# Two down projections in one run, in two alternating PSUM banks, in a ternary convolution with a mixture-of-experts block behind it (8 cores)

## The chip, the cores and the metric

The kernel runs on all 8 cores of one Trainium2 chip. Each core takes 4 of the 32 images; there are no transfers between cores. The time of a run is that of the slowest core, in device microseconds, and the metric is the median of such runs.

## The reference, cut to what matters

```python
# x: (32, 64, 56, 56) float32; conv: 64 -> 64 channels, 3x3, padding 1, weights ternary, x quantised per channel
ws = max(mean(|w|), 1e-6);  dqw = clip(round(w / ws), -1, 1) * ws
xs = 127 / max over all images |x|;  dqx = clip(round(x * xs), -128, 127) / xs
x = conv(dqx, dqw) + bias
# mixture of experts on tokens t = group_norm(x), 32 groups, 64 channels; E = 8, I = 128, top 2
probs = softmax(t @ Wg);  topw, topi = top_k(probs, 2);  gates = topw / sum(topw), scattered over E
h = silu(t @ w1 + b1) * (t @ w3 + b3)            # per expert
ye = h @ w2 + b2                                  # the down projection, per expert
out = x + sum_e gates_e * ye_e + shared expert(t)
```

Every token goes through all 8 experts and the shared one; the gates are zero for six of them.

## The kernel before, in words

An image lies in SBUF as 128 partitions (64 channels for the even rows, 64 for the odd rows) by 1568 positions, cut into 4 tiles of 392. The first 117 us are a prologue: all 32 images are read once for the maxima, then images 0 and 1 are convolved. Then come four passes p = 0 to 3 (one per image), each of 36 steps k: steps 0 to 3 are the shared expert on the four tiles, the others one routed expert on one tile. While pass p runs, VectorE, ScalarE and GpSimd also prepare image p+1 (group norm, tokens, routing; "preparing pass": p = 0 to 2), and quantise image p+2, which is convolved at the end of pass p (p = 0, 1).

One step on each engine:
- TensorE (`body`, L1217): the high half of the up product of step k-1 (`up_u_high`, 2 matmuls), the gate product of step k (`up_g`, 4), the low half of the up product of step k (`up_u_low`, 2), then the small products that fall into this step, then `down` of step k-2 (L1202). All of these up products are issued by one helper line, L1172, with 128 columns of weights and 392 tokens. A down product (L1213) is two fp32 matmuls of 64 columns of weights side by side in the array, one for each row parity; the trace shows each as two, so four per down.
- ScalarE: `silu` of step k (L648, 128x784), the copies of small products (L558, L566), `expert_out` of step k-2 (L660, bias added, PSUM to a ring of 12 buffers), now and then a token half (L590) or a rounding (L605).
- VectorE: `hidden` of step k (L950: (up + bias) x silu, 128x784, PSUM to a ring of 4), then one or more `mix` (L974: expert output times gate row), the links of the top-2 and gate chain (L883 to L926), the norm (L855 `xn`), the low token halves (L864 `t_low`) and quantising (L796).
- GpSimd: the mixes of the even experts (L509, from pass 1 on) and all adds into the accumulators (L520).

Three PSUM slots of two banks each hold the gate and the up product of a step in turn: the gate product of step k takes slot 2k mod 3 and the up product slot (2k+1) mod 3. So the gate product of step k+2 writes the slot from which `hidden` of step k reads, and the up product of step k+1 the slot from which `silu` of step k reads. There are two more banks: `ye`, in which every down product lands (only the last but one of the kernel goes to `aux`), and `aux`, in which the small products land (group mean and variance, route, logits, gate rows).

The order is written out by hand: constants `AT_...` name the step of each piece of preparation, `FIRST_...` those of pass 0, and `mix_at(p, k)` the step in which expert output k is mixed. `DOWN_LAG = 2`, `LAG = 3`. The waits around the change:

```python
pe.wait_ge(h_done, STEPS * p + k - 1)      # up_g of step k: hidden of step k-2 has read the slot
pe.wait_ge(s_done, STEPS * p + k)          # up_u_low of step k: silu of step k-1 has read the slot
pe.wait_ge(ye_read, kk)                    # down of step k: expert_out of step k-1 has read ye
```

## Time and profile before

| | us |
|---|---|
| median of 3 runs | 519.2 (517.95 to 519.48) |
| the profiled execution | 521.3 |
| span of its slowest core (core 1) | 519.7 |
| spans of all cores | 516.2 to 519.7 |
| PE busy | 414.8 (80%) |
| DVE (VectorE) busy | 360.5 (69%) |
| ACT (ScalarE) busy | 256.4 (49%) |
| POOL (GpSimd) busy | 218.7 (42%) |

The times in the rows of the trace are us from the start of the span of core 1. A matmul's recorded length is modelled and overlaps the next one's, so the pace of TensorE is read from start to start. The brackets behind a row of the timeline hold the idle time of the engine before it and what ended it.

### The profile page before, as it was taken

Reading aid. Unit: us, or ns where it says so; the run is one execution under the profiler, and the core shown is the slowest. Engines: PE = TensorE matmul, PEld = TensorE weight load, DVE = VectorE, ACT = ScalarE, POOL = GpSimd, SP = SyncE. Lnnn points to the kernel's source line nnn. Section 1 sums busy time; section 2 is a strip of 40 time slices with the busy share of each in tenths; the row PEclk is TensorE's granted clock in tenths of the full one; section 3 lists DMA queues with packets and bytes.
Section 4 is the critical chain, followed back from the end, with each engine's and each line's share of the span. In section 5 each row is a group of like instructions: output and inputs, shape, how many; then the busy total and the mean of one; then the engine's idle time right before and its main releaser. Section 6 shows DMA issues by size and latency. Waiting matters only on the chain.

```text
span 519.7 us, 8139 instructions; the slowest of 8 cores (516.2 to 519.7 us)
## 1 busy us (share of the span) xinstructions
PE 414.8 (80%) x2112; PEld 284.8 (55%) x2112; DVE 360.5 (69%) x490; ACT 256.4 (49%) x357; POOL 218.7 (42%) x202
## 2 busy tenths in 40 slices
PE   0000000989999999899999999999999999999995
PEld 0000000979666655587667666866666656666662
DVE  1678867637689789876786878458858775555555
ACT  0010000237685655535766664468566665666663
POOL 4000000210130369670466695406656862465552
PEclk9999999999999999999999999999999999999998
DMA  7999999440004726548006430570134108204500
...
DMA packets 12717, 62.27 MB, mean 120 GB/s; under 512 B 2816, under 2 KB 5248, under 8 KB 10496
## 3 DMA queue, kind: packets, MB, share of 16 engines
...
q8 instruction: 19, 0.31, 0.3%
...
## 4 chain that ended last, share of the span: by engine, by line
PE 59%; DMA 17%; DVE 11%; issue 6%; ACT 2%; POOL 1%; SPq 1%; DVEq 1%; POOLq 0%; ACTq 0%
PE slot L1172 35%; PE ye L1213 18%; DMA amring<-in_x 13%; PE slot L1046 4%; DVE prod L974 3%; DVE h L950 2%; DMA q_oth<-q_own 2%; DVE amall L719 2%; DMA amring<-gates_d 2%; PE aux L1107 1%; ACT s L648 1%; POOL acc L520 1%; ACT mstage L660 1%; DVE mstage L950 0%; DMA gates_d<-gT 0%
## 5 line engine op out<-in xcount | busy, mean ns | idle before, releaser
L1172 PE MATMUL slot<-toka,mw 128*128 128x392 f32 x576 | 212.9, 370 | 5.1 <-DVE h L950 3.7
L1172 PE MATMUL slot<-tokb,mw 128*128 128x392 f32 x576 | 196.1, 341 | 0.0
L648 ACT ACTIVATE s<-slot,b_sb 128x784 f32<-128x784 f32 x144 | 131.8, 916 | 91.7 <-PE slot L1172 91.5
L950 DVE SCALAR_TENSOR_TENSOR h<-slot,b_sb,s 128x784 f32<-128x784 f32 x108 | 111.6, 1034 | 73.6 <-PE slot L1172 56.7
L1172 PEld LDWEIGHTS slot<-toka,mw 128*128 128x128 f32 x576 | 107.9, 187 | 94.5 <-issue 93.9
L520 POOL TENSOR_TENSOR acc<-acc,prod 128x392 f32<-128x392 f32 x80 | 87.9, 1099 | 125.6 <-DVE prod L974 122.9
L1172 PEld LDWEIGHTS slot<-tokb,mw 128*128 128x128 f32 x576 | 108.4, 188 | 0.0
L1213 PE MATMUL ye<-h,w_sb 128*64 128x392 f32 x428 | 94.0, 518 | 0.3 <-ACT mstage L660 0.3
L660 ACT ACTIVATE ye<-ye,b_sb 128x392 f32<-128x392 f32 x108 | 63.7, 590 | 27.6 <-PE ye L1213 26.9
L719 DVE TENSOR_REDUCE amall<-amring 128x1 f32<-128x1568 f32 x28 | 49.6, 1784 | 18.2 <-DMA amring<-in_x 18.0
L950 DVE SCALAR_TENSOR_TENSOR mstage<-slot,b_sb,s 128x784 f32<-128x784 f32 x36 | 37.2, 1033 | 24.3 <-PE slot L1172 22.5
L520 POOL TENSOR_TENSOR acc<-acc,pprod 128x392 f32<-128x392 f32 x44 | 47.0, 1069 | 9.0 <-POOL pprod L509 9.0
L1141 PE MATMUL ye<-half_sb 128*128 128x128 f32 x78 | 11.5, 319 | 45.5 <-DVE amall L757 45.5
L481 POOL TENSOR_TENSOR mw<-mstage,mw 128x2304 fp32r<-128x2304 f32 x1 | 5.3, 5287 | 94.0 <-ACT mw L629 94.0
L974 DVE TENSOR_TENSOR prod<-ye,amring 128x392 f32<-128x392 f32 x63 | 39.1, 630 | 4.0 <-POOL acc L520 1.1
L1141 PEld LDWEIGHTS ye<-half_sb 128*128 128x128 f32 x78 | 11.3, 234 | 45.6 <-issue 45.6
L1136 PE MATMUL aux<-wsum,half_sb 128*128 128x1 f32 x2 | 0.6, 348 | 44.7 <-DVE wsum L739 44.7
L605 ACT ACTIVATE q_own<-qtmp,magic_sb 128x784 fp32r<-128x784 f32 x8 | 7.4, 947 | 56.8 <-DVE qtmp L796 50.9
L1213 PEld LDWEIGHTS ye<-h,w_sb 128*64 128x64 f32 x428 | 21.2, 134 | 25.6 <-issue 25.3
L1213 PE MATMUL ye<-mstage,w_sb 128*64 128x392 f32 x144 | 31.7, 517 | 1.3 <-ACT mstage L660 1.3
L660 ACT ACTIVATE mstage<-ye,b_sb 128x392 f32<-128x392 f32 x35 | 20.6, 589 | 20.1 <-PE ye L1213 19.6
L509 POOL TENSOR_TENSOR pprod<-ye,amring 128x392 f32<-128x392 f32 x29 | 30.5, 1051 | 0.0
(117 smaller groups left out, 347.2 us busy)
## 6 DMA issues: line engine op xcount, KB each, us to landing
...
```

Of the source, the lines that this page charges most:

```text
L509: pool.tensor_tensor(pprod[:], ye_sb[k % YE_RING][:], gb[t % 2][:, e - 1, :], ALU.mult).then_inc(mixed_p, 1)
L520: pool.tensor_tensor(acc[t][:], acc[t][:], product(p, k)[:], ALU.add).then_inc(acc_done, 1)
L605: act.activation(q_own[:, rows, 1:1 + W], qtmp[:].rearrange("p (j w) -> p j w", w=W)[:, rows], ACT.Identity, bias=magic_sb[:, 0:1]).then_i ...
L648: act.activation(s_sb[k % 2][:], g_slot(k)[:, :, 0:TN], ACT.Silu, bias=b13_sb[:, expert_of(k), 0:1]).then_inc(s_done, 1)
L660: act.activation(ye_sb[k % YE_RING][:], y_bank(p, k)[:, 0:TN], ACT.Identity, bias=b2_sb[:, expert_of(k):expert_of(k) + 1]).then_inc(ye_rea ...
L719: dve.tensor_reduce(amall[:, i * AM_RING + j + 1:i * AM_RING + j + 2], amring[:, j, :], AX.X, ALU.max, apply_absolute_value=True).then_inc ...
L950: dve.scalar_tensor_tensor(h_sb[k % H_RING][:], u_slot(k)[:, :, 0:TN], b13_sb[:, expert_of(k), 1:2], s_sb[k % 2][:], ALU.add, ALU.mult).th ...
L974: dve.tensor_tensor(product(p, k)[:], ye_sb[k % YE_RING][:], gb[t % 2][:, e - 1, :], ALU.mult).then_inc(mixed_v, 1)
L1046: ins = pe.matmul(conv_out[t], cw[:, k, hl, dx].rearrange("p a c -> p (a c)"), (q_own, q_oth)[k][:, t * TR:(t + 1) * TR, dx:dx + W], start ...
L1141: pe.matmul(ye[:, 0:P], half_sb[:], half_sb[:], start=True, stop=True)
L1172: ins = pe.matmul(out[:, a, 0:TN], mw[:, expert_of(k), w, part, :], tok[par][a][:, tokens(k)], start=start, stop=not start)
L1213: ins = pe.matmul(y_bank(p, k)[a * C:(a + 1) * C, 0:TN], w2_sb[:, expert_of(k), :], h_sb[k % H_RING][:, a, :], start=True, stop=True)
```

## The change

`ye` and `aux` become two banks `ye[0]` and `ye[1]`; the down product of step k lands in `ye[k % 2]`. From step 14 of pass 0 on (`batched`), even steps make no down product and odd steps k make those of k-3 and k-2, one straight after the other, ahead of the small products. Until then there is one per step, as before. A small product of step k lands in the bank `ye[(k + 1) % 2]`, and so waits for the read of the down product before it there; a down product waits for the reads of all small products ahead of it in the order. ScalarE's two `expert_out` of an odd step come behind its other work of the step.

The preparation is put into even steps for VectorE (mean, variance, xn, top-2, gates, quantising, route, logits) and, for ScalarE's token halves and rounding, into odd ones. The low token halves are made in four pieces of 784 columns instead of eight of 392. Mixes are put off to the next even step.

```diff
-AT_AGGR, AT_MEAN, AT_DEV, AT_VAR, AT_RSTD, AT_APPLY = 1, 3, 4, 6, 5, (7, 8)
-AT_HIGH, AT_LOW = (8, 9, 10, 11), (9, 10, 11, 12, 13, 13, 14, 15)
-AT_QUANT, AT_ROUND, AT_ROUTE, AT_LOGITS = (16, 17), (18, 19), 17, 18
-AT_TOP, AT_EXP = (19, 20, 20, 21, 22, 23, 23, 24, 25, 26, 27, 28), 25
-AT_GATES = 30, 31, 31, 32, 32, 33, 34, 34
+BATCH_FROM = 14
+AT_AGGR, AT_MEAN, AT_DEV, AT_VAR, AT_RSTD, AT_APPLY = 2, 4, 4, 6, 6, (8, 8)
+AT_HIGH, AT_LOW = (9, 11, 13, 15), (10, 12, 14, 16)
+AT_QUANT, AT_ROUND, AT_ROUTE, AT_LOGITS = (18, 20), (19, 21), 18, 20
+AT_TOP, AT_EXP = (22, 22, 22, 24, 24, 24, 26, 26, 28, 28, 28, 30), 27
+AT_GATES = 32, 32, 32, 32, 34, 34, 34, 34
...
-FIRST_APPLY, FIRST_HIGH, FIRST_LOW = (7, 8), (8, 9, 10, 11), (9, 10, 11, 12, 13, 13, 14, 15)
-FIRST_SHARED, FIRST_MIX, FIRST_EXP = 13, 17, 17
+FIRST_APPLY, FIRST_HIGH, FIRST_LOW = (8, 8), (9, 10, 11, 12), (10, 11, 12, 14)
+FIRST_SHARED, FIRST_MIX, FIRST_EXP = 13, 17, 19
...
+AUX_AT = {(0, "weights"): (-1, 0), (0, "mean"): (-1, 1), (0, "var"): (-1, 2), (0, "route"): (0, FIRST_ROUTE),
+          (0, "logits"): (0, FIRST_LOGITS), (0, "gates"): (0, FIRST_GT)}
+for _n in range(1, N_IMG):
+    AUX_AT |= {(_n, "mean"): (_n - 1, AT_MEAN), (_n, "var"): (_n - 1, AT_VAR), (_n, "route"): (_n - 1, AT_ROUTE),
+               (_n, "logits"): (_n - 1, AT_LOGITS), (_n, "gates"): (_n - 1, STEPS)}
+AUX_ORDER = sorted(AUX_AT, key=AUX_AT.get)
+def aux_before(p, k):
+    return sum(at < (p, k) for at in AUX_AT.values())
...
 def mix_at(p, k):
+    at = k + LAG
     if p == 0:
-        return FIRST_SHARED + k // 2 if k < TILES else max(k + LAG, FIRST_MIX + (k - TILES) * SLOPE // 8)
-    return k + LAG
+        at = FIRST_SHARED + k // 2 if k < TILES else max(k + LAG, FIRST_MIX + (k - TILES) * SLOPE // 8)
+    return at + at % 2 if p or at > BATCH_FROM else at
+def batched(p, k):
+    return p > 0 or k >= BATCH_FROM
+def downs(p, k):
+    if batched(p, k):
+        return [m for m in (k - 3, k - 2) if m >= 0] if k % 2 else []
+    return [k - 2] if k >= 2 else []
...
-        ye = ctx.enter_context(nc.psum_tensor("ye", [P, 512], F32))
-        aux = ctx.enter_context(nc.psum_tensor("aux", [P, 512], F32))
+        ye = [ctx.enter_context(nc.psum_tensor(f"ye_{i}", [P, 512], F32)) for i in range(2)]
+        def aux(n, what):
+            p, k = AUX_AT[n, what]
+            return ye[1 if p < 0 else (k + 1) % 2]
...
                 for k in range(STEPS):
                     silu(p, k)
+                    if not batched(p, k):
+                        for m in downs(p, k):
+                            expert_out(p, m)
...
-                    if k >= DOWN_LAG:
-                        expert_out(p, k - DOWN_LAG)
...
+                    if batched(p, k):
+                        for m in downs(p, k):
+                            expert_out(p, m)
...
             def aux_free(n, what):
                 pe.wait_ge(aux_read, aux_use(n, what))
+                p, k = AUX_AT[n, what]
+                if STEPS * p + k > 2:
+                    pe.wait_ge(ye_read, STEPS * p + k - 2)
...
-            def down(p, k):
+            def down(p, k, at):
                 kk = STEPS * p + k
                 pe.wait_ge(h_done, kk + 1)
-                if y_bank(p, k) is aux:
-                    pe.wait_ge(aux_read, len(AUX_ORDER) - 1)
-                elif kk:
-                    pe.wait_ge(ye_read, kk)
+                pe.wait_ge(aux_read, aux_before(p, at))
+                if kk > 1:
+                    pe.wait_ge(ye_read, kk - 1)
...
                     up_g(p, k, par, prep)
                     up_u_low(p, k, par, prep)
+                    for m in downs(p, k):
+                        down(p, m, k)
...
-                    if k >= DOWN_LAG:
-                        down(p, k - DOWN_LAG)
...
-                down(p, STEPS - 2)
+                down(p, STEPS - 2, STEPS)
...
-                down(p, STEPS - 1)
+                down(p, STEPS - 1, STEPS + 1)
```

## Rows read from the trace of the kernel before

**Rows 1.** The page: its head, and TensorE's line of the slices (tenths busy).
```profile
span 519.7 us, 8139 instructions; the slowest of 8 cores (516.2 to 519.7 us)
...
PE   0000000989999999899999999999999999999995
```
**Rows 2.** Busy times by stretch: end of pass 0, pass 1, pass 3.
```profile
core 1: us, PE busy (x) PEld busy (x) DVE busy (x) ACT busy (x) POOL busy (x), PEclk, DMA share, GB/s
198.00:220.00 22.00, 19.41 (x91) 10.87 (x89) 19.52 (x26) 11.47 (x15) 17.43 (x16) 1.00 0.57 131
...
232.00:321.00 89.00, 88.19 (x442) 58.51 (x442) 67.77 (x94) 58.89 (x81) 52.14 (x47) 1.00 0.37 91
...
426.00:511.00 85.00, 84.74 (x421) 55.13 (x419) 45.66 (x55) 52.44 (x70) 45.03 (x45) 1.00 0.38 90
```
**Rows 3.** Timeline of TensorE: first up product of step 19, last of pass 0.
```profile
172.77 0.44 PE L1172 MATMUL slot<-toka,mw 128*128 128x392 f32 x1
...
219.97 0.45 PE L1172 MATMUL slot<-toka,mw 128*128 128x392 f32 x1
```
**Rows 4.** Timeline of one step in pass 1, all engines.
```profile
300.58 0.34 PE L1172 MATMUL slot<-tokb,mw 128*128 128x392 f32 x1
300.85 0.20 PEld L1213 LDWEIGHTS ye<-h,w_sb 128*64 128x64 f32 x4 [0.26 <-issue]
300.86 0.88 PE L1213 MATMUL ye<-h,w_sb 128*64 128x392 f32 x4
301.24 0.50 PE L1213 MATMUL ye<-h,w_sb 128*64 128x392 f32 x2
301.66 0.45 PE L1172 MATMUL slot<-toka,mw 128*128 128x392 f32 x1
301.95 0.34 PE L1172 MATMUL slot<-tokb,mw 128*128 128x392 f32 x1
...
302.53 1.04 DVE L950 SCALAR_TENSOR_TENSOR mstage<-slot,b_sb,s 128x784 f32<-128x784 f32 x1 [0.60 <-PE slot L1172]
302.66 0.34 PE L1172 MATMUL slot<-tokb,mw 128*128 128x392 f32 x1
...
303.15 0.92 ACT L648 ACTIVATE s<-slot,b_sb 128x784 f32<-128x784 f32 x1 [0.66 <-PE slot L1172]
303.28 0.55 PE L1213 MATMUL ye<-h,w_sb 128*64 128x392 f32 x2
```
**Rows 5.** Timeline near the end of pass 0, where TensorE waits for VectorE.
```profile
216.74 1.03 DVE L950 SCALAR_TENSOR_TENSOR h<-slot,b_sb,s 128x784 f32<-128x784 f32 x1 [0.31 <-DVE gr L920]
217.69 0.56 DVE L974 TENSOR_TENSOR prod<-ye,amring 128x392 f32<-128x392 f32 x1
217.92 0.42 PE L1172 MATMUL slot<-toka,mw 128*128 128x392 f32 x1 [1.12 <-DVE h L950]
...
218.17 0.34 PE L1172 MATMUL slot<-tokb,mw 128*128 128x392 f32 x1
```
**Rows 6.** Timeline of VectorE in step 11 of pass 0.
```profile
155.25 0.42 DVE L922 TENSOR_TENSOR gt<-gt,gr 98x256 f32<-98x256 f32 x1
155.77 0.30 DVE L924 CAST gt_hi<-gt 98x256 fp32r<-98x256 f32 x1
```
**Rows 7.** VectorE by line in pass 1: groups, and single lines (ns min/median/max).
```profile
L887 DVE TENSOR_TENSOR eq<-eq,rev_sb 98x256 f32<-98x256 f32 x1 | 1.1, 1131 | 0.1
...
L864 DVE SCALAR_TENSOR_TENSOR toka<-xn,gnb_sb,toka x4: 620/621/1449, 257.5 to 270.4; 64x392 fp32r<-64x392 f32 x4
...
L855 DVE TENSOR_SCALAR xn<-x,gmean,gain x2: 674/980/1285, 252.7 to 254.8; 128x784 f32<-128x784 f32 x2
```
**Rows 8.** Timeline of TensorE in step 16 of pass 1.
```profile
270.51 0.42 PE L1172 MATMUL slot<-toka,mw 128*128 128x392 f32 x1 [0.42 <-DVE h L950]
```
**Rows 9.** VectorE by line and shape, 176 to 220 us: the mixes.
```profile
L974 DVE TENSOR_TENSOR prod<-ye,amring 128x392 f32<-128x392 f32 x14 | 10.4, 762 | 0.6 <-DVE lg L893 0.3 <-DVE eq L885 0.3
```
**Rows 10.** Timeline of TensorE between passes 2 and 3.
```profile
421.76 0.45 PE L1172 MATMUL slot<-toka,mw 128*128 128x392 f32 x1
...
424.58 0.88 PE L1213 MATMUL ye<-mstage,w_sb 128*64 128x392 f32 x4 [0.37 <-ACT mstage L660]
```

More of the change, by code:

```diff
@@ L82 @@
 H_RING = 4
-DOWN_LAG = 2
 WARM_CONV, WARM_NORM = 31, 8
@@ L95, in expert_of @@
     return 0 if k < TILES else (k - TILES) % E + 1
-AUX_PREP = ["mean", "var", "route", "logits", "gates"]
-AUX_ORDER = [(0, "weights")] + [(n, what) for n in range(N_IMG) for what in AUX_PREP] + [(N_IMG, "tail")]
-AUX_ORDER.remove((0, "gates"))
-AUX_ORDER.insert(AUX_ORDER.index((1, "var")) + 1, (0, "gates"))
+AUX_AT = {(0, "weights"): (-1, 0), (0, "mean"): (-1, 1), (0, "var"): (-1, 2), (0, "route"): (0, FIRST_ROUTE),
[6 more added lines that the diff above has]
+    return sum(at < (p, k) for at in AUX_AT.values())
 def aux_use(n, what):
@@ L678, in body @@
                         logits(0)
+                    if p == 0 and k == FIRST_GT:
+                        gate_rows(0)
                     if prep and k == AT_MEAN:
@@ L1020, in body @@
                         small(n, k, True)
[L1021 to L1026 removed]
+                    for j in range(NH):
+                        if prep and at_apply[j] == k:
+                            apply(n, npar, j)
+                    if prep and k in at_low:
+                        t_low(n, npar, at_low.index(k) // 2, at_low.index(k) % 2)
                     if ahead and k in AT_QUANT:
@@ L1090, in group_mean @@
                 pe.wait_ge(mean_done, n + 1)
-                pe.matmul(aux[:, 0:1], group_sb[:], mv[:, 0:1], start=True, stop=True).then_inc(aux_done, 1)
+                pe.matmul(aux(n, "mean")[:, 0:1], group_sb[:], mv[:, 0:1], start=True, stop=True).then_inc(aux_done, 1)
             def group_var(n):
@@ L1116, in logits @@
                 for b in range(TB):
-                    ins = pe.matmul(aux[0:RB, b * GRP * E:(b + 1) * GRP * E], lgT[:, b * RB:(b + 1) * RB], fold_sb[:],
-                                    start=True, stop=True)
+                    ins = pe.matmul(aux(n, "logits")[0:RB, b * GRP * E:(b + 1) * GRP * E],
+                                    lgT[:, b * RB:(b + 1) * RB], fold_sb[:], start=True, stop=True)
                 ins.then_inc(aux_done, 1)
@@ L1227, in body @@
                         logits(0)
+                    if p == 0 and k == FIRST_GT:
+                        gate_rows(0)
                     if prep and k == AT_MEAN:
```

64 lines of the change are left out of this document (25 added, 39 removed).

## The prediction

> **What bounds the kernel now.** I read the page's head first: the cores lie within 3.5 us of each other, so the slowest one speaks for all; its slices show TensorE at 9 tenths or more in nearly every slice from 117 us to the end [rows 1]. The busy times by stretch then say who sets the pace of each pass: PE 88.2 of 89 us in pass 1 beside VectorE's 67.8, 84.7 of 85 in pass 3, at a full granted clock, so there is no clock to win back; only the end of pass 0 has PE idle (2.6 of 22 us), with VectorE at 19.5 [rows 2]. So a microsecond less of TensorE's own order counts in passes 1 to 3 (pass 2 looks like pass 1), and pass 0 from step 19 is VectorE's: 47.2 us from its first up product at 172.77 to the pass's last at 219.97 [rows 3], for 17 steps of 2.44, which would be 41.5.
>
> **One step, on TensorE.** In the timeline of one step [rows 4] matmuls of the up products start every 0.178 us (301.95 to 302.66 are four), eight per step. The last one ahead of a down starts at 300.58, the down at 300.86 (0.28, not 0.18), the down's second pair of half-width matmuls at 301.24 (0.38 after the first), the next up at 301.66 (0.42 later) and the second up at 301.95 (0.29, not 0.18). So a step is 8 x 0.178 = 1.42 for the ups, and 0.10 (way in) + 0.38 + 0.42 + 0.11 (way out) = 1.02 for a down: 2.44, and this length repeats in nearly all steps of passes 1 to 3.
>
> **Part 1, two downs in one run.** A run of two has the way in and the way out once. The first pair took 0.55 and the later pair 0.50 [rows 4]: the first pays about 0.05 for weights that weren't loaded ahead, so a pair inside a run should cost 0.38 - 0.05 = 0.33. Two downs back to back stand nowhere in this trace. Bounds for the second one: 2 x 0.33 = 0.66 below, a full 1.02 above; I take 0.66, as inside one down all four weight loads are over in 0.20 us, far ahead of the later pair [rows 4], and nothing sets the second down apart from that. Gain 0.36 per run. Runs: odd steps 3 to 35 in passes 1 to 3, 17 each, and 15 to 35 in pass 0, 11: 62 in all, 22.3 us gross (62 x 0.36).
>
> **Part 2, what the empty step uncovers.** Between an up product of an even step and the next odd one there is now no down, and the gate product of step k+2 writes the slot that VectorE's hidden product of step k must have read (k odd). Clock from the first up behind the downs (301.66 = 0). The second up starts at 0.29 and ends step k's up product; VectorE starts 0.58 later (301.95 to 302.53), at 0.87, and takes 1.04 [rows 4]: 1.91. From its end to TensorE's start is 0.15 (216.74 + 1.03 to 217.92), and the first matmul after such a wait is followed at 0.25, not 0.18 (217.92, 218.17) [rows 5]. So the gate product may start at 2.06. By itself TensorE would be there 9 matmuls after 0.29, at 1.89. Stall 0.17, weights not loaded ahead 0.07: 0.24 handed back per run. A pair of steps is then 2.06 + 0.25 + 3 x 0.178 = 2.84 for the low up product, 3.02 + 0.27 = 3.29 for the downs, + 0.38 + 0.33 + 0.33 + 0.42 = 4.75, against 4.87. In passes 1 to 3, 17 x 0.24 = 4.1 each. Where route (1.42) and logits (0.66) lie between, the stall is covered, and mean and variance cover 0.1 each: 0.7 less in passes 1 and 2 (3.4), 0.5 less in pass 0 (11 x 0.24 - 0.5 = 2.1).
>
> **Part 3, VectorE's work in even steps.** Within the pair, ScalarE's silu of the even step starts 0.49 after the fourth gate matmul (302.66 to 303.15) and takes 0.92 [rows 4]: 1.00 + 0.49 + 0.92 = 2.41, so the even hidden product starts near 2.45. It blocks VectorE for 0.95 (216.74 to 217.69) [rows 5], to 3.40. The next odd hidden product is due at 4.75 + 0.87 = 5.62. So 2.2 us hold whatever an even step adds, and the excess goes straight onto TensorE, since the odd product is now the one that it waits for. Prices: a mix 0.47 (its 0.56 less the 0.09 in which the next may start, as for the hidden product); a link of the top-2 chain 0.42, with 0.31 before a hidden product or a mix that follows it (at 216.74) [rows 5] and 0.10 before another link (155.25 + 0.42 to 155.77) [rows 6]. Per preparing pass: step 8, mix, gain and two xn of 0.98 on the mean [rows 7], 2.7; step 22, three links and a mix, 2.5, or 3.2 if its last one takes 1.13 as L887 did [rows 7], say 2.8; step 24 the same with plain links, 2.4; step 28 with two mixes, 2.9; step 32, four gate links and a mix, 2.3 to 3.0, say 2.7. Excess 0.5, 0.6, 0.1 (a pair just held up leaves the next more room), 0.7, 0.5: 2.4 per pass. Token halves of 784 columns in steps 10 to 16 (a piece of 392 took 0.62 at the median, 1.45 at the worst [rows 7]; doubled without the fixed part some 1.1 to 1.7) plus a mix fit, as do the quantising steps. In return the VectorE stall of pass 1 at 270.51 goes (0.42 idle, plus 0.17 in which the matmul before is drawn longer than the spacing) [rows 8]; for pass 2 I take half.
>
> Pass 0: even steps 18 to 34 carry 3, 3, 1, 3, 3, 1, 3, 3 and 1 mixes at 0.76 busy (0.67 apart) [rows 9] beside quantising, top-2 and gates. 3.3, 3.3, 3.3, 4.4, 3.1, 2.8, 3.2 and 4.0 us for steps 18 to 32 exceed the room by 6.3 in all, in place of today's 5.7 from step 19 and some 0.3 ahead of it [rows 3]: +0.3. The mixes left over behind the last step are seven on VectorE as before. Steps 10 and 11 there come ahead of the runs but get token pieces twice as long beside the gates of image 0, whose links are short there (0.30 to 0.42) [rows 6]: about 2.3 and 2.45 us plus 0.95 each, 1.8 more than two steps of 2.44 hold. Today's reader comes 1.89 + 1.02 - 2.06 = 0.85 after it could, and that slack swallows part: +1.0.
>
> **Part 4, the banks.** Small products in the idle bank need ScalarE's read of the down of the step before, which comes ahead of the silu that starts at 1.49; nothing waits. One place differs: at a pass's end the last down shares its bank with the gate rows, so it waits for ScalarE's copy of them. In passes 0 and 1 a convolution lies between and hides it. From pass 2 to 3 nothing does: the gates end some 1.1 to 2.1 after 421.76, and gate rows, copy and handoffs come to about 1.4, so the last down starts 2.5 to 3.5 after it instead of 2.82 (424.58) [rows 10]; it also waits for its hidden product (1.04 + 0.15 behind the gates) and then never starts below 2.82: +0.5. At the very end VectorE's chain of four mixes and four adds behind the last hidden product is the same: 0.
>
> **Sum.** Pass 0: -4.0 + 2.1 + 0.3 + 1.0 = -0.6. Pass 1: -6.1 + 3.4 + 2.4 - 0.6 = -0.9. Pass 2: -6.1 + 3.4 + 2.4 - 0.3 + 0.5 = -0.1. Pass 3: -6.1 + 4.1 = -2.0. Together -3.6: the profiled execution goes from 521.3 to 517.7, and the median of the runs shown, 2.1 lower (519.2), to 515.6. A measurement of this kernel tells about 0.3% (1.6 us) from no change.
>
> **Rivals.**
> A, the handoff is no wait: if VectorE's odd hidden product came 0.17 sooner and its even work fitted, 14 us more stay: about 502. Against it, the 0.58, 1.04 and 0.15 are the same in every step that I looked at. Chance 0.08.
> B, slower: VectorE's even work grows. It is now a block behind the hidden product, and GpSimd's adds start as soon as the first mix of that block is done. A link took 0.42 or 1.13, a token piece 0.62 or 1.45, xn 0.67 or 1.29 [rows 6, 7]. If each preparing pass has six such meetings more than I counted (0.7 each), passes 1 and 2 give back 8 us and pass 0 some 3: 515.6 + 11 = 526.6; half of it, 521. It decides from the point where the excess per preparing pass is over 4.5 instead of 2.4 us. The Trainium skill (SBUF — State Buffer, section "SBUF: two separate sides") says that a VectorE operation with two operands in SBUF and a GpSimd operation lock each other out for the whole instruction; by that rule every such meeting costs up to the rest of an add, and the long rows above agree. Chance 0.20.
> C, no difference: the second down pays for its weights again, 0.05 in its first pair (62 x 0.05 = 3.1 us, 518.7) or in both (6.2 us, 521.8); around 520. The Trainium skill (TensorE: Matmul & The Clock Gate, section "The mechanism") says weight loads overlap running matmuls only between different row groups, which would make every pair pay, this rival's upper end; the rows don't agree, as all four loads of a down end while its first pair runs [rows 4]. Chance 0.15.
> D, the run doesn't do what it says: the second down costs all of 1.02. Then the gross is nil: 515.6 + 22.3 = 538. Chance 0.02.
>
> **Numbers.** My forecast, 511 to 518.5, has 0.55. Faster: forecast 0.55 + A 0.08 = 0.63, less a little for its upper edge, 0.61. Same: most of C and that edge, 0.17. Slower: B without its near edge, D and the upper end of C, 0.22. The range leaves out A and the far half of B and D: 509 to 523.
>
> **What would show it.** Right: down runs of eight matmuls 1.46 us from first start to next up; step pairs of 4.75 in pass 3; each odd step's first gate matmul after a wait on L950's counterpart of about 0.17; longer waits at steps 9, 23, 29 and 33 of passes 1 and 2; pass 3 at 83.9 us. Wrong: pairs of 4.52 (A), mixes and chain steps of over 1 us on the mean (B), pairs of matmuls 0.38 apart inside a run (C).

## The result, and the profile after

The change makes the kernel slower: 534.66 us median of 4 runs (534.01 to 536.07) against 518.65 for the kernel before on the same chip, ratio 1.0303, 95% interval 1.0285 to 1.0321. The forecast was 515.6. The profiled execution took 534.63 us, its slowest core (core 6) 533.1.

First the page's head and two of its slice lines, which answer to [rows 1]: each digit stands for 13.3 us, and TensorE's busy tenths now have a dent in the 14th to 17th (173 to 227 us, the second half of pass 0). The granted clock has one as well in the 14th to 16th, which the kernel before did not have.

```profile
span 533.1 us, 8262 instructions; the slowest of 8 cores (528.8 to 533.1 us)
...
PE   0000002999999679699999997999999979999994
...
PEclk9999999999999888999999999999999999999998
```

Then busy times by stretch, as in [rows 2] (us, PE, PEld, DVE, ACT, POOL busy, granted clock, DMA share, GB/s): pass 0, 1, 2 and 3, and 3.4 us inside pass 0.

```profile
121.00:228.00 107.00, 93.61 (x466) 64.35 (x464) 79.69 (x114) 59.18 (x84) 40.09 (x33) 0.95 0.32 73
240.00:334.00 94.00, 87.43 (x446) 60.32 (x445) 64.90 (x91) 58.80 (x82) 52.56 (x46) 0.98 0.35 85
345.00:437.00 92.00, 86.09 (x448) 60.66 (x447) 61.53 (x84) 56.89 (x79) 48.48 (x42) 1.00 0.32 71
440.00:525.00 85.00, 84.68 (x430) 57.66 (x428) 45.70 (x56) 53.48 (x71) 47.04 (x47) 1.00 0.39 90
...
177.00:180.40 3.40, 3.35 (x14) 3.38 (x15) 0.78 (x1) 0.92 (x2) 0.00 (x0) 0.50 0.00 0
```

The reader is to see that VectorE is not busier than before in pass 1 (64.9 us, where it was 67.8 [rows 2]) and TensorE yet idle for 6.6 of 94 us: what was lost is placement, not work. In pass 0 about 10 us ran at the half clock, which is a granted clock of 0.50, the 1.2 GHz level: three stretches of 3.4 us, from 177.0, 187.2 and 200.9 on (the rounded mean of 0.95 agrees: 0.05 x 107 x 2 = 10.7).

A pass's length is the time from its first up product to its last, read from the timeline as in [rows 3]. The medians over the eight cores, with the kernels of the experiments (the ratio is to the kernel before on the same chip; "between" is the time from pass 2 to 3, "tail" from the last up product to the end; the two other gaps are 11.8 to 12.9 us everywhere, except where the text says so). In experiment 1 the four runs took 539.1 to 546.4 us, and in the longest, which is its profile, cores 2 and 3 had a granted clock of 0.81 for 159 us: its ratio says only that it isn't faster than the kernel after, and its passes are read from the medians.

| kernel | ratio (95% interval) | pass 0 | 1 | 2 | 3 | between | tail |
|---|---|---|---|---|---|---|---|
| before | 1 | 96.0 | 89.0 | 88.8 | 85.9 | 3.6 | 8.4 |
| after | 1.0303 (1.0285 to 1.0321) | 106.1 | 92.9 | 91.1 | 83.6 | 3.7 | 9.0 |
| 1 no runs | 1.0424 (1.0357 to 1.0492) | 104.2 | 93.2 | 94.3 | 85.9 | 4.0 | 9.2 |
| 2 runs from pass 1 on | 1.0124 (1.0084 to 1.0164) | 97.2 | 92.9 | 91.1 | 83.6 | 3.7 | 9.0 |
| 3 exponentials early | 1.0268 (1.0221 to 1.0315) | 109.1 | 89.7 | 89.4 | 84.0 | 4.2 | 9.0 |
| 4 fill | 1.0297 (1.0260 to 1.0335) | 108.1 | 91.8 | 91.1 | 83.6 | 3.7 | 9.0 |
| 5 run in pass 3 only | 0.9959 (0.9947 to 0.9972) | 96.1 | 89.0 | 88.8 | 83.6 | 3.6 | 9.2 |
| 6 spread | 1.0101 (1.0084 to 1.0119) | 98.0 | 88.3 | 88.0 | 85.2 | 6.2 | 9.0 |
| 7 pass 0's mixes as before | 1.0187 (1.0172 to 1.0202) | 100.0 | 93.3 | 91.1 | 83.6 | 3.7 | 9.0 |
| 8 outputs first | 1.0196 (1.0178 to 1.0214) | 102.3 | 91.1 | 92.6 | 83.6 | 3.9 | 9.0 |
| 9 repaired | 0.9955 (0.9940 to 0.9971) | 98.2 | 86.2 | 86.6 | 84.0 | 4.0 | 9.0 |
| 10 mixes last | 1.0295 (1.0271 to 1.0319) | 106.8 | 92.7 | 91.8 | 83.6 | 3.7 | 9.0 |
| 11 repaired in all passes | 0.9885 (0.9869 to 0.9900) | 96.4 | 86.2 | 86.6 | 84.0 | 4.0 | 9.0 |
| 12 mixes of pass 0 bunched | 1.0145 (1.0129 to 1.0162) | 100.9 | 89.0 | 88.8 | 85.9 | 3.6 | 8.4 |

So the change gave back 2.3 us in pass 3 and cost 10.1, 3.9 and 2.3 in passes 0, 1 and 2, and 0.6 in the tail. With 0.1 between passes 2 and 3 these make 14.7 of the 16.0 us; the other 1.3 were not located. The 3.9 of pass 1 holds a stretch at the half clock near its end on six of the eight cores (92.8 to 93.4 us); the two without it took 91.8.

The pairs of steps (first up product to first up product, medians) say where pass 0 lost its time: the eight pairs of steps 20 to 35 took 53.9 us, before 44.3. It lies in three of them: steps 20 and 21 (10.2 for 4.9), 26 and 27 (8.7 for 5.2), 32 and 33 (7.6 for 5.9).

**The run itself, in pass 3.** The timeline of TensorE and VectorE, one odd and one even step:

```profile
481.28 0.44 PE L1192 MATMUL slot<-toka,mw 128*128 128x392 f32 x1
...
482.15 1.03 DVE L967 SCALAR_TENSOR_TENSOR h<-slot,b_sb,s 128x784 f32<-128x784 f32 x1 [1.54 <-PE slot L1192]
...
483.33 0.41 PE L1192 MATMUL slot<-toka,mw 128*128 128x392 f32 x1
...
483.58 0.34 PE L1192 MATMUL slot<-tokb,mw 128*128 128x392 f32 x1
...
484.55 1.21 PE L1231 MATMUL ye<-h,w_sb 128*64 128x392 f32 x6
484.93 0.14 PEld L1231 LDWEIGHTS ye<-h,w_sb 128*64 128x64 f32 x2 [0.19 <-issue]
485.26 0.14 PEld L1231 LDWEIGHTS ye<-h,w_sb 128*64 128x64 f32 x2 [0.18 <-issue]
```

From 481.28 the hidden product starts at 0.87 and ends at 1.90, and TensorE resumes at 2.05 with 0.25 to the next matmul: Part 2's chain (0.87, 1.91, 2.06), within 0.01. Weight loads inside the run come 0.33 apart, each while the pair before it runs. In this pass the 16 pairs of steps from step 4 on take 4.74 to 4.77.

**Where TensorE stands idle.** The list of waits, where the kernel before had 3.7 us in the first row:

```profile
PE slot L1192 <- DVE h L967: 16.9, 16, 3.0
DVE den L929 <- POOL ew L505: 5.3, 2, 2.6
PE slot L1192 <- DVE mstage L967: 4.6, 7, 2.1
PE ye L1137 <- ACT yes L672: 3.6, 2, 3.1
```

Waits for VectorE come to 21.5 us. They and the other waits of the list stand in three kinds of places.

*A burst of mixes in pass 0 (step 24).* First VectorE, then GpSimd, then TensorE:

```profile
193.36 1.03 DVE L967 SCALAR_TENSOR_TENSOR h<-slot,b_sb,s 128x784 f32<-128x784 f32 x1 [0.68 <-ACT s L660]
194.31 0.41 DVE L906 TENSOR_REDUCE mx<-eq 98x32 f32<-98x256 f32 x1
194.82 0.42 DVE L908 TENSOR_TENSOR oh<-eq,mx 98x256 f32<-98x256 f32 x1
195.56 2.36 DVE L991 TENSOR_TENSOR prod<-yes,amring 128x392 f32<-128x392 f32 x3 [0.31 <-DVE oh L908]
197.84 1.23 DVE L910 SCALAR_TENSOR_TENSOR lg<-oh,lg 98x256 f32<-98x256 f32 x1
199.38 1.98 DVE L967 SCALAR_TENSOR_TENSOR h<-slot,b_sb,s 128x784 f32<-128x784 f32 x2 [0.31 <-DVE lg L910]
...
196.27 3.67 POOL L532 TENSOR_TENSOR acc<-acc,prod 128x392 f32<-128x392 f32 x3 [2.87 <-DVE prod L991]
...
200.56 0.42 PE L1192 MATMUL slot<-toka,mw 128*128 128x392 f32 x1 [2.98 <-DVE h L967]
200.82 0.49 PE L1192 MATMUL slot<-tokb,mw 128*128 128x392 f32 x1
201.11 0.53 PE L1192 MATMUL slot<-toka,mw 128*128 128x392 f32 x1
```

GpSimd starts adding 0.15 after the first mix is done, and with three products ready it adds three times without a pause (196.27 to 199.94). Three mixes take 2.36 us where they would take 0.56 + 2 x 0.48 = 1.52, and the link behind them 1.23 instead of 0.42: the third mix and the link start while an add runs. From one hidden product to the next VectorE takes 6.0 us; TensorE stands idle for 2.98, and then its matmuls start 0.29 and more apart instead of 0.18, at the half clock.

*The logits of pass 0 (step 20).* ScalarE and TensorE:

```profile
173.23 1.39 DVE L812 TENSOR_SCALAR qtmp<-xin,xs 128x784 f32<-128x784 f32 x1
...
174.83 0.95 ACT L617 ACTIVATE q_own<-qtmp,magic_sb 128x784 fp32r<-128x784 f32 x1 [3.28 <-DVE qtmp L812]
175.69 1.04 ACT L672 ACTIVATE yes<-ye,b_sb 128x392 f32<-128x392 f32 x2
176.62 0.91 ACT L660 ACTIVATE s<-slot,b_sb 128x784 f32<-128x784 f32 x1
...
177.05 1.56 PE L1137 MATMUL ye<-fold_sb,lgT 128*98 128x64 f32 x8 [3.11 <-ACT yes L672]
```

The logits land in the bank that holds a down product of step 19. ScalarE reads that behind its rounding of step 19, the rounding waits for VectorE's quantising, and that stands behind three mixes. Then come 3.4 us at a granted clock of 0.50.

*The gates of pass 1 (step 32).* VectorE, then GpSimd, then TensorE:

```profile
322.66 1.03 DVE L967 SCALAR_TENSOR_TENSOR h<-slot,b_sb,s 128x784 f32<-128x784 f32 x1 [0.18 <-ACT s L660]
326.33 0.18 DVE L929 TENSOR_SCALAR den<-ew 98x32 f32<-98x32 f32 x1 [2.64 <-POOL ew L505]
...
323.60 1.02 POOL L532 TENSOR_TENSOR acc<-acc,prod 128x392 f32<-128x392 f32 x1
324.57 1.65 POOL L505 TENSOR_TENSOR ew<-e_sb,dl 98x8 f32<-98x8 f32 x1
...
329.57 0.41 PE L1192 MATMUL slot<-toka,mw 128*128 128x392 f32 x1 [2.21 <-DVE h L967]
```

The fourth of GpSimd's exponentials is written behind an add, so the denominator waits 2.64 us for it, with the mix and the next hidden product queued behind that wait on VectorE.

### The profile page after: what moved, and what is told of

It is laid out like the page before. It is cut to its first block, busy times and chain, and to the rows that moved or that the text cites. A ratio compares the mean times of both kernels' runs of the same rounds, so it can differ in the third digit from the quotient of the medians.

```text
span 533.1 us, 8262 instructions; the slowest of 8 cores (528.8 to 533.1 us)
## 1 busy us (share of the span) xinstructions
PE 409.3 (77%) x2112; PEld 293.6 (55%) x2112; DVE 354.9 (67%) x479; ACT 254.8 (48%) x357; POOL 221.7 (42%) x201
## 4 chain that ended last, share of the span: by engine, by line
PE 61%; DVE 14%; DMA 14%; issue 6%; ACT 3%; DVEq 1%; SPq 0%; ACTq 0%
PE slot L1192 34%; PE ye L1231 17%; DMA amring<-in_x 13%; PE slot L1062 6%; DVE prod L991 3%; DVE h L967 3%; DVE amall L735 2%; ACT s L660 2%; PE ye L1161 2%; DVE mstage L967 1%; PE ye L1127 1%; DMA q_oth<-q_own 1%; DVE xn L871 1%; PE ye L1137 1%; ACT yes L672 1%
## 5 line engine op out<-in xcount | busy, mean ns | idle before, releaser
L1192 PE MATMUL slot<-toka,mw 128*128 128x392 f32 x576 | 210.6, 366 | 22.6 <-DVE h L967 16.9
L532 POOL TENSOR_TENSOR acc<-acc,prod 128x392 f32<-128x392 f32 x81 | 93.5, 1154 | 139.9 <-DVE prod L991 136.6
L1231 PE MATMUL ye<-h,w_sb 128*64 128x392 f32 x432 | 91.1, 527 | 0.0
L672 ACT ACTIVATE yes<-ye,b_sb 128x392 f32<-128x392 f32 x108 | 62.5, 586 | 19.8 <-PE ye L1231 16.9
L991 DVE TENSOR_TENSOR prod<-yes,amring 128x392 f32<-128x392 f32 x67 | 45.1, 695 | 5.8 <-POOL acc L532 1.1
L532 POOL TENSOR_TENSOR acc<-acc,pprod 128x392 f32<-128x392 f32 x43 | 44.5, 1034 | 8.8 <-POOL pprod L521 8.8
L1161 PE MATMUL ye<-half_sb 128*128 128x128 f32 x78 | 11.8, 325 | 44.9 <-DVE amall L773 44.9
L493 POOL TENSOR_TENSOR mw<-mstage,mw 128x2304 fp32r<-128x2304 f32 x1 | 5.3, 5327 | 92.6 <-ACT mw L641 92.6
L1231 PEld LDWEIGHTS ye<-h,w_sb 128*64 128x64 f32 x432 | 25.2, 140 | 33.4 <-issue 33.4
L1231 PE MATMUL ye<-mstage,w_sb 128*64 128x392 f32 x144 | 30.2, 497 | 1.7 <-ACT gT L570 0.8
L499 POOL TENSOR_TENSOR rstd<-gvar,mhalf_sb 128x1 f32<-128x1 f32 x4 | 2.2, 558 | 62.5 <-ACT gvar L578 62.5
```

What stands on the lines that cost most here:

```text
L532: pool.tensor_tensor(acc[t][:], acc[t][:], product(p, k)[:], ALU.add).then_inc(acc_done, 1)
L672: act.activation(ye_sb[k % YE_RING][:], ye[k % 2][:, 0:TN], ACT.Identity, bias=b2_sb[:, expert_of(k):expert_of(k) + 1]).then_inc(ye_read, 1)
L991: dve.tensor_tensor(product(p, k)[:], ye_sb[k % YE_RING][:], gb[t % 2][:, e - 1, :], ALU.mult).then_inc(mixed_v, 1)
L1161: pe.matmul(ye[0][:, 0:P], half_sb[:], half_sb[:], start=True, stop=True)
L1192: ins = pe.matmul(out[:, a, 0:TN], mw[:, expert_of(k), w, part, :], tok[par][a][:, tokens(k)], start=start, stop=not start)
L1231: ins = pe.matmul(ye[k % 2][a * C:(a + 1) * C, 0:TN], w2_sb[:, expert_of(k), :], h_sb[k % H_RING][:, a, :], start=True, stop=True)
```

## The experiments

**1. The runs taken out.**

```diff
 def batched(p, k):
-    return p > 0 or k >= BATCH_FROM
+    return False
```


> Changed kernel with no run of two downs anywhere (one down per step in all passes), the rest of the change kept: the two banks, the preparation and the mixes in even steps. Theory 1 (the run makes VectorE's odd hidden product the thing that TensorE waits for, so that the preparation heaped on even steps, harmless by itself, is paid in full): 519 to 524 us, that is 10 to 15 us under the changed kernel, with pass 3 back at 85.9 us and passes 1 and 2 within 1.5 us of those of before. Theory 2 (the new places of mixes and preparation cost by themselves, through GpSimd's adds and exps that come too late): 530 us or more, with the same long steps 11, 31 and 35 in passes 1 and 2.

Measured: 1.0424, passes 104.2 / 93.2 / 94.3 / 85.9. The first of the theories fell. The loss is there without any run. By the medians the runs by themselves are worth 2.3 us in pass 3, 3.2 in pass 2, little in pass 1, and cost 1.9 in pass 0. But a stretch at the half clock fell now in the one kernel, now in the other. Cores that had none in the pass took 92.8 here and 91.8 in the kernel after in pass 1, 93.1 and 91.1 in pass 2: the runs are worth 1.0 and 2.0 there.

**2. Pass 0 without runs and with its mixes not put off.**

```diff
-BATCH_FROM = 14
+BATCH_FROM = 36
```


> Changed kernel with runs only from pass 1 on; in pass 0 one down per step and the mixes where they were before, but its preparation of image 1 still in even steps. Theory 1 (most of the loss is pass 0, where three mixes in one even step hold up VectorE, TensorE stands for 3 us at a time and its granted clock falls to half for stretches of 3.4 us): pass 0 goes from 107.7 us back to 97 to 99, the total to 524 to 526 us, no half-clock stretch left in pass 0. Theory 2 (pass 0 is slow because of the preparation's places, not of the runs and the rounded mixes): pass 0 stays above 104 us and the total above 531.

Measured: 1.0124, pass 0 at 97.2 (8.9 us less), passes 2 and 3 unchanged. What is left of pass 0's loss, 1.2 us, belongs to the preparation moved there.

**3. The exponentials two steps earlier.**

```diff
-AT_TOP, AT_EXP = (22, 22, 22, 24, 24, 24, 26, 26, 28, 28, 28, 30), 27
+AT_TOP, AT_EXP = (22, 22, 22, 24, 24, 24, 26, 26, 28, 28, 28, 30), 25
...
-FIRST_SHARED, FIRST_MIX, FIRST_EXP = 13, 17, 19
+FIRST_SHARED, FIRST_MIX, FIRST_EXP = 13, 17, 17
```


> Changed kernel with GpSimd's exps two loop steps earlier (25 as before instead of 27, and 17 instead of 19 in pass 0). Theory 1 (the 2.6 us that VectorE waits for the last exp at step 32 is what holds up steps 31 to 35): the wait for ew goes, step 35 of pass 1 falls from 6.95 to under 4.5 us, of pass 2 from 5.44 to under 4.0, total 528 to 531 us (4 to 6 us less, the half-clock stretch at the end of pass 1 among it). Theory 2 (VectorE's even step 32 is too long by its own operations): no wait for ew either, but steps 33 and 35 keep their excess and the total stays within 1.5 us of 534.7.

Measured: 1.0268; pass 1 at 89.7 (3.2 less), pass 2 at 89.4 (1.7 less), pass 0 3 us longer. The row "DVE den <- POOL ew" (5.3 us) is gone from the list of waits. Of the 3.2, 1.1 is the stretch at the half clock, which no core has in pass 1 now; against the cores without it the step is worth 2.1. The constant also says which two mixes of even experts VectorE makes in GpSimd's place, so one mix of VectorE moved with it, from step 30 to 26; its share was not separated. In pass 0, whose constant moved too, the earlier exponentials meet more mixes; and there is one more stretch of 3.4 us at the half clock (13.7 us in all, 10.2 in the kernel after); which of them costs the 3 us was not taken apart.

**4. TensorE kept busy through the pauses.** Ten matmuls of constants ahead of a gate product that waits: four places in pass 0, one each in passes 1 and 2.

```diff
+                    if (p, k) in ((0, 23), (0, 27), (0, 33), (0, 35), (1, 35), (2, 35)):
+                        fill(p, k, 10)
                     up_g(p, k, par, prep)
```


> Changed kernel with ten small matmuls of constants into an idle bank just ahead of the gate products that wait longest: steps 23, 27, 33 and 35 of pass 0 and step 35 of passes 1 and 2. They fall into time in which TensorE stands still. Theory 1 (the granted clock falls to half because TensorE stood still for 2 to 3 us, and the half-clock matmuls behind it are part of the loss): the half-clock stretches at 201 and 331 us go, total 530 to 532 us (each such stretch costs up to 1.7 us). Theory 2 (the clock falls for another reason, or its loss hides in waits for VectorE anyway): total within 1 us of 534.7 or above it by the fillers' own time.

Measured: 1.0297, no change. Pass 1 gets 1.1 us shorter (its step 35 goes from 6.95 to 5.44), pass 0 2.0 longer: there the time at half clock shrinks (10.2 to 5.1 us), and step 27 from 7.78 to 6.26, but step 29 grows from 3.23 to 4.62, and step 23 on the median from 4.2 to 6.7. In step 23 the filling is itself in the way: on core 2 it waits 0.86 us for a read of ScalarE, takes 2.2, and VectorE then waits 1.89 for the product behind it. So the fallen clock cost 1.1 us in pass 1; what it cost in pass 0 this experiment can't say (experiments 7 and 12 can).

**5. Only the structure, in pass 3 of the kernel before.** Nothing is prepared there, so Parts 1 and 2 stand alone. Odd downs of that pass go to the other bank, its mixes to even steps.

```diff
-            return aux if (p, k) == (N_IMG - 1, STEPS - 2) else ye
+            return aux if p == N_IMG - 1 and k % 2 else ye
...
+def downs(p, k):
+    if p == N_IMG - 1:
+        return [m for m in (k - 3, k - 2) if m >= 0] if k % 2 else []
+    return [k - DOWN_LAG] if k >= DOWN_LAG else []
...
-    return k + LAG
+    return k + LAG + (k + LAG) % 2 if p == N_IMG - 1 else k + LAG
```


> Kernel before with the runs of two downs in pass 3 alone (the pass that prepares nothing), its mixes in even steps, odd downs in the bank of the small products, and nothing else changed. Theory 1 (the run itself saves what the rows say, 0.36 per pair less 0.24 for the wait that it uncovers, and only the rest of the change costs): pass 3 goes from 85.9 to 83.7 us, the tail gives back up to 0.6, passes 0 to 2 stay at 96.1, 89.0 and 88.8; total 517.3 to 518.3 against 519.5 (ratio 0.997). Theory 2 (the gain of pass 3 in the changed kernel came from elsewhere): pass 3 at 85.9, no difference.

Measured: 517.91 against 520.23, 0.9959; pass 3 at 83.6 instead of 85.9, the tail 0.8 longer. The tail's share is one mix. In the kernel after, VectorE's first mix behind the last hidden product meets an add of GpSimd and takes 1.37 instead of 0.56:

```profile
525.85 1.02 POOL L532 TENSOR_TENSOR acc<-acc,pprod 128x392 f32<-128x392 f32 x1 [0.20 <-POOL pprod L521]
...
525.92 1.37 DVE L991 TENSOR_TENSOR prod<-yes,amring 128x392 f32<-128x392 f32 x1
527.22 0.55 DVE L991 TENSOR_TENSOR prod<-mstage,amring 128x392 f32<-128x392 f32 x1
```

**6. The links spread, about one per step, and the exponentials early.** Experiment 2, and:

```diff
-AT_AGGR, AT_MEAN, AT_DEV, AT_VAR, AT_RSTD, AT_APPLY = 2, 4, 4, 6, 6, (8, 8)
+AT_AGGR, AT_MEAN, AT_DEV, AT_VAR, AT_RSTD, AT_APPLY = 2, 4, 4, 6, 6, (8, 9)
...
-AT_TOP, AT_EXP = (22, 22, 22, 24, 24, 24, 26, 26, 28, 28, 28, 30), 27
+AT_TOP, AT_EXP = (21, 22, 22, 23, 24, 24, 25, 26, 27, 28, 29, 30), 25
-AT_GATES = 32, 32, 32, 32, 34, 34, 34, 34
+AT_GATES = 31, 32, 32, 33, 33, 34, 34, 35
```


> Changed kernel with runs from pass 1 on, GpSimd's exps at loop step 25, and the top-2 and gate links spread one per step (21, 22, 22, 23, 24, 24, 25 to 30; 31, 32, 32, 33, 33, 34, 34, 35), the second xn in step 9; the small products stay in even steps. Odd steps get the short links, since the even hidden product that follows them has 1.7 us to spare. Theory 1 (what the preparation costs is its heaping behind the even hidden product plus the late exps): passes 1 and 2 go from 92.8 and 91.1 to 86 to 87.5, pass 0 is 96 to 97, pass 3 83.7; total 513 to 516, faster than before. Theory 2 (a run leaves VectorE no room for a preparing pass at all): passes 1 and 2 stay above 88.9 and the total above 519.

Measured: 1.0101; passes 1 and 2 at 88.3 and 88.0, 4.6 and 3.1 less than in experiment 2. The exponentials are early here too, and they alone gave 3.2 and 1.7 (experiment 3), so the spreading is worth 1.4 in each. But the last gate link, in step 35, is too late: 13.9 us behind pass 0 instead of 12.1, 6.2 between passes 2 and 3 instead of 3.7, and pass 3 takes 1.6 more. Most of it is lost again.

**7. Pass 0's mixes where they were, its runs kept.**

```diff
-    return at + at % 2 if p or at > BATCH_FROM else at
+    return at + at % 2 if p else at
```


> Changed kernel with runs from step 14 of pass 0, but the mixes of pass 0 in the steps of before (one or two per step) instead of up to three in an even one. Theory 1 (pass 0 is slow by the bursts of three mixes, the second and third of which meet GpSimd's adds, 1.39 us each): pass 0 falls from 106 to 98 to 100 us, total 527 to 529. Theory 2 (pass 0 is slow by the runs, the burst being only its form): pass 0 stays above 103 and the total above 532.

Measured: 1.0187, pass 0 at 100.0: 6.1 us of its 10.1 are the bunched mixes. By line, its 16 mixes from the ordinary ring take 8.9 us together, those of the kernel after 12.5, and those of the kernel before 11.5:

```profile
L991 DVE TENSOR_TENSOR prod<-yes,amring 128x392 f32<-128x392 f32 x16 | 8.9, 579 | 2.5 <-DMA amring<-gates_d 1.6 <-DVE m L912 0.3 <-DVE p L933 0.3
```
```profile
L991 DVE TENSOR_TENSOR prod<-yes,amring 128x392 f32<-128x392 f32 x16 | 12.5, 822 | 1.6 <-DVE m L912 0.7 <-DVE oh L908 0.3 <-DVE eq L918 0.3
```
```profile
L974 DVE TENSOR_TENSOR prod<-ye,amring 128x392 f32<-128x392 f32 x16 | 11.5, 737 | 1.6 <-DMA amring<-gates_d 1.0 <-DVE lg L893 0.3 <-DVE eq L885 0.3
```

The dearer mixes are thus only a part of the 6.1 us. Another part is the clock: pass 0 has three stretches at the half clock in the kernel after and here one on the median core. Here it took 98.6 us on the core with none, 99.9 to 100.3 on the five with one, and 101.6 and 101.8 on the two with two, so a stretch goes with some 1.5 us, and two more make some 3 (an estimate). The edit doesn't separate the pauses from the stretches behind them.

**8. ScalarE reads the downs ahead of its token halves and rounding.**

```diff
+                    if batched(p, k):
+                        for m in downs(p, k):
+                            expert_out(p, m)
                     if prep and k in at_high:
...
-                    if batched(p, k):
-                        for m in downs(p, k):
-                            expert_out(p, m)
```


> Changed kernel with ScalarE's two expert outputs of an odd step ahead of its token half or rounding of that step instead of behind. Theory 1 (the logits of step 20 wait for the read of a down, that read queues behind the rounding, and the rounding behind VectorE's quantising: a wait that the shared banks make, 3.1 us in pass 0, 0.5 in pass 1): step 20 of pass 0 falls from 6.14 to 3.3 us and the half-clock stretch behind it goes; total 531 to 533. Theory 2 (VectorE is behind anyway and the wait only moves to the next gate product): step 20 falls, steps 21 and 23 of pass 0 grow by as much, total within 1 us of 534.7.

Measured: 1.0196. Step 20 of pass 0 goes from 6.14 to 2.17 us, that of pass 1 from 2.86 to 2.18; passes 0 and 1 are 3.8 and 1.8 shorter; in pass 0 the median core has one stretch at the half clock in place of three. In pass 1 the step itself gave 0.7 of the 1.8 and the rest is the stretch at the half clock, which no core has there now. Pass 2 came out 1.5 longer in the median of the cores, so passes 1 and 2 together gained 0.3, and the cores say why. It took 91.3 on cores 0 and 6 and 92.4 to 92.8 on the others; here are the windows over it on core 0 and then on core 1, columns as above, and the one to read is the granted clock:

```profile
340.00:434.00 94.00, 87.55 (x459) 60.48 (x457) 63.29 (x88) 58.40 (x81) 53.49 (x47) 1.00 0.27 64
```
```profile
340.00:434.00 94.00, 87.30 (x448) 58.93 (x446) 64.54 (x89) 57.67 (x79) 51.79 (x46) 0.98 0.28 64
```

The same pause of 2.20 us near the end of the pass (TensorE waiting for VectorE's hidden product) was followed by the half clock on core 1 and not on core 0, and that was worth 1.1 to 1.5 us.

**9. All of it together**: experiment 6's edit (gates at 31, 32, 32, 33, 33, 34, 34, 34), experiment 8's order, and for passes 1 to 3 the mixes behind the links and quantising of their step:

```diff
+                    for q, j in V_MIXES:
+                        if p and q == p and mix_at(p, j) == k:
+                            mix(p, par, j)
                 late = [j for q, j in V_MIXES if q == p and mix_at(p, j) >= STEPS]
```

> Changed kernel with runs from pass 1 on, exps at loop step 25, links spread one per step but the gates done by step 34, ScalarE's expert outputs ahead of its token half and rounding, and from pass 1 on each even step's mixes behind all other VectorE work of the step, so that GpSimd's adds start when VectorE goes on to hidden products, which read PSUM. Theory 1 (VectorE's work fits beside runs if it is placed so that it neither meets GpSimd nor stands between a hidden product and TensorE): passes 1 and 2 at 86.3 to 87.5, pass 3 at 83.7, pass 0 at 97, the stretch between passes 0 and 1 back to 12.2 and between 2 and 3 to 3.7; total 515 to 517. Theory 2 (a preparing pass has no room whatever the order): passes 1 and 2 stay at 88 or above, total above 519.

Measured: 517.41 against 519.31, 0.9955: faster than both kernels. Pass 1 takes 86.2, pass 2 86.6.

**10. The mixes last, alone**: experiment 9's last edit on the kernel after.

> Changed kernel with only one thing different: from pass 1 on the mixes of an even step come behind all other VectorE work of that step. Theory 1 (collisions of VectorE's small operations with GpSimd's adds, which start behind the first mix, are a large part of the excess of passes 1 and 2): step 11 falls from 4.5 to under 3.8 us, steps 17, 25 and 27 to 3.2; pass 1 from 92.8 to 90 to 91, pass 2 from 91.1 to 89 to 90; total 530 to 532. Theory 2 (the excess is the late exps and plain length): passes 1 and 2 fall by less than 0.7 us each.

Measured: 1.0295, no change. Steps 11 and 33 of pass 1 shrink (4.52 to 3.24, 3.72 to 3.22), but step 35 grows from 6.95 to 8.74, as the gates still wait for the late exponentials. The order of the mixes is worth something only once these are early.

**11. Experiment 9 with pass 0's constants of the kernel before** for quantising, rounding, route, logits, top-2, exponentials, gates and xn.

```diff
+P0_QUANT, P0_ROUND, P0_ROUTE, P0_LOGITS = (16, 17), (18, 19), 17, 18
+P0_TOP, P0_GATES = (19, 20, 20, 21, 22, 23, 23, 24, 25, 26, 27, 28), (30, 31, 31, 32, 32, 33, 34, 34)
...
-FIRST_APPLY, FIRST_HIGH, FIRST_LOW = (8, 8), (9, 10, 11, 12), (10, 11, 12, 14)
-FIRST_SHARED, FIRST_MIX, FIRST_EXP = 13, 17, 19
+FIRST_APPLY, FIRST_HIGH, FIRST_LOW = (7, 8), (9, 10, 11, 12), (10, 11, 12, 14)
+FIRST_SHARED, FIRST_MIX, FIRST_EXP = 13, 17, 17
```


> The repaired kernel (517.4) with pass 0 given back the tables of the kernel before for quantising, rounding, route, logits, top-2, exponentials, gates and xn. If the 2 us that its pass 0 still loses come from the preparation that was put into even steps there, pass 0 falls from 98 to 96 to 96.5, the gap behind it from 12.7 to 12.2, and the median to 514.5 to 515.5. Rival (what pass 0 loses is the low token halves in four pieces of 784 columns and the order of the expert outputs, which this edit leaves): pass 0 stays at 98 and the time at 517. Passes 1 to 3 stay at 86.2, 86.6 and 84.0.

Measured: 513.33 (512.41 to 513.59) against 519.02, 0.9885 (0.9869 to 0.9900), the fastest kernel of the study. Pass 0 takes 96.4 and the gap behind it 12.2. The windows of its four passes, columns as above, show no stretch below full clock:

```profile
121.40:217.90 96.50, 92.78 (x468) 60.54 (x467) 77.48 (x116) 60.41 (x84) 41.67 (x35) 1.00 0.37 81
230.00:316.20 86.20, 85.26 (x443) 59.60 (x443) 64.36 (x88) 58.75 (x81) 48.08 (x45) 1.00 0.39 91
328.00:414.70 86.70, 85.51 (x444) 59.79 (x442) 62.94 (x83) 57.25 (x78) 45.89 (x43) 1.00 0.32 73
418.60:502.60 84.00, 83.32 (x424) 57.10 (x422) 46.55 (x56) 52.72 (x70) 45.93 (x46) 1.00 0.40 91
```

The passes and gaps account for 2.5 of the 4.1 us below experiment 9; the rest was not located.

**12. One doubtful edit alone, on the kernel before**: in pass 0 mixes above step 14 go to the next even step.

```diff
-        return FIRST_SHARED + k // 2 if k < TILES else max(k + LAG, FIRST_MIX + (k - TILES) * SLOPE // 8)
+        at = FIRST_SHARED + k // 2 if k < TILES else max(k + LAG, FIRST_MIX + (k - TILES) * SLOPE // 8)
+        return at + at % 2 if at > 14 else at
```


> The kernel before with one edit: in pass 0 the mixes of steps above 14 are put off to the next even step. Nothing else moves, no down is made in a run. My theory (three mixes behind one hidden product of VectorE make the next hidden product late, and TensorE has no slack there because the gate product needs the slot): pass 0 grows from 96 to 99 to 102 us, the median to 522 to 525. Rival (the bunched mixes cost only together with the runs of downs, since a down every step leaves 0.85 us of slack): 519 to 520, pass 0 within 1 us of 96. Passes 1 to 3 stay at 89.0, 88.8 and 85.9 either way.

Measured: 1.0145, pass 0 at 100.9 (+4.9) and the gap behind it 13.7 where it was 12.2 (+1.5); passes 1 to 3 don't move. Bunching alone costs 6.4 us of passes and gaps (7.6 by the medians of the runs), with one down per step and no other edit. VectorE in steps 20 and 21, then TensorE in step 23, on core 5:

```profile
180.24 1.40 DVE L975 TENSOR_TENSOR prod<-mstage,amring 128x392 f32<-128x392 f32 x1
181.56 1.24 DVE L888 TENSOR_TENSOR eq<-eq,rev_sb 98x256 f32<-98x256 f32 x1
183.10 1.03 DVE L951 SCALAR_TENSOR_TENSOR h<-slot,b_sb,s 128x784 f32<-128x784 f32 x1 [0.31 <-DVE eq L888]
```
```profile
184.28 0.67 PE L1173 MATMUL slot<-toka,mw 128*128 128x392 f32 x1 [2.02 <-DVE h L951]
184.74 0.53 PE L1173 MATMUL slot<-tokb,mw 128*128 128x392 f32 x1
185.07 0.53 PE L1173 MATMUL slot<-toka,mw 128*128 128x392 f32 x1
```

It is the pattern of step 24 above: a slow mix, a slow link, a pause of TensorE, half clock behind it. On core 0 the same pause comes without the half clock:

```profile
183.51 0.41 PE L1173 MATMUL slot<-toka,mw 128*128 128x392 f32 x1 [2.03 <-DVE h L951]
183.76 0.34 PE L1173 MATMUL slot<-tokb,mw 128*128 128x392 f32 x1
183.94 0.35 PE L1173 MATMUL slot<-toka,mw 128*128 128x392 f32 x1
```

Step 23 took 6.20 us on core 5 and 4.71 on core 0. All cores have a stretch later in the pass. The two that have this one too took 102.4 us for pass 0, the six others 100.9: it cost 1.5 us, though VectorE sets the pace there.

## Why the prediction was wrong

**Parts 1 and 2 held.** Pass 3 was to take 83.9 us and took 83.6; pairs of steps 4.75; experiment 5, which has nothing else, gained the same 2.3. In preparing passes, too: Parts 1 and 2 alone say -6.1 + 3.4 = -2.7 for pass 1, so 86.3, and experiments 9 and 11 took 86.2. That it agrees so well is in part luck: the stall that I also took away (-0.6) would make it 85.7, and some 0.5 of excess is left there (the pairs of steps 30 and 32 take 5.0 in place of 4.75). Rivals A, C and D are out: the handoff waits as told, the second down pays for nothing, and the gross is there.

**Part 3 failed, in its pass 0 term (+0.3).** The steps that I listed exceed the room of 2.2 us by 9.8 in all; I wrote 6.3, taking 3.5 off because a pair just held up leaves the next more room, and gave no working for that. Set against today's 6.0 it left +0.3. The eight pairs of steps behind that list took 9.6 us more than before. The bunching of the mixes makes up most of it: 6.1 us (experiment 7) and, on the kernel before, 6.4 with the gap (experiment 12). Three things are in it:

- The price of a burst. GpSimd, which before got a product now and then, gets three, adds for 3.7 us on end, and each add holds up what VectorE starts meanwhile. In step 24 three mixes took 2.36 us, where my price from [rows 9] makes 0.76 + 2 x 0.67 = 2.10, and the link behind them 1.23, where I had 0.42: 1.1 more than in the sum. The Trainium skill (SBUF — State Buffer, section "SBUF: two separate sides") says the lock is held for the whole instruction, and the rows agree: the mix of the tail ended at 527.29, 0.42 behind the end of the add (526.87) that it had met, a little less than the 0.55 that it takes by itself. This is rival B's mechanism, to which I gave 0.20 and 3 us in pass 0.
- Where it falls. VectorE's busy time hardly grew (80.8 us from the first product of the pass to its last on core 6, where the kernel before has 79.2 on core 1), so dearer operations can't be the whole cost: the burst stands between one hidden product and the next, and there TensorE waits.
- The half clock behind the pauses, which I had put at nothing.

How the 6 us divide between them was not measured. The 2.4 us per preparing pass were mis-sized as well: without a stretch at the half clock pass 1 took 91.8 and pass 2 91.1, 5.6 and 4.5 above experiment 11, and most of what is above 2.4 is the next point. The sign that I gave for them was also one pair early: the hidden product of step 9 frees the slot for the gate product of step 11, so in pass 1 steps 11, 25, 31 and 35 are the long ones (4.5, 3.8, 4.1 and 6.5 us on the median, where 3.2 is usual), not 9, 23 and 29.

**What I didn't cost at all: GpSimd's share of a moved step.** The diff moves AT_EXP from 25 to 27 and FIRST_EXP from 17 to 19. I counted links, mixes and pieces on VectorE and nothing on GpSimd's own queue. The wait that it makes (2.64 us on VectorE) was worth 2.1 us in pass 1 (3.2 with the clock) and 1.7 in pass 2 (experiment 3, with one mix moved along).

**Part 4, "nothing waits", was wrong.** I checked that ScalarE's read comes ahead of the next silu, not what is queued ahead of it. The change puts both reads of an odd step behind the rounding, which waits for VectorE. That cost 3.8 us in pass 0 and 0.7 in pass 1 (experiment 8; its shares overlap with the other points', as a late VectorE is needed for it, and the 3.8 hold two stretches at the half clock). The term for the boundary of passes 2 and 3, +0.5, came out at +0.1, and the tail's 0 at +0.6.

**The clock.** I wrote that there was no clock to win back, and didn't ask what a pause would cost. In pass 0 it was 10.2 us at half clock. Each fall cost 1.1 to 1.5 us in passes 1 and 2 (experiments 4 and 8) and, between cores of one kernel, some 1.5 in pass 0 as well (experiments 7 and 12). Three of them would be some 4 us of the 10.1 (an estimate; they come with the pauses, and no run takes them away alone).

**Pass 0's runs.** With the mixes as before they cost 2.8 us (100.0 against 97.2) where I had -4.0 + 2.1 = -1.9. That part of pass 0 is VectorE's, as I said at the start; a microsecond less of TensorE's order can't shorten it, yet I put the gain into the sum in full and left it to the list of Part 3 to take it back, which it did with 0.3. What makes the runs cost something, beyond not gaining, wasn't taken apart; the same constant also puts ScalarE's reads behind its other work from step 14 on, as in experiment 8.

The shares of pass 0 are: bunched mixes 6.1, runs (with the late reads) 2.8, preparation 1.2, in all 10.1, each measured with the ones before it taken away, the last as what is left.
